# Convolution: a block's sum stays in one PSUM bank, ScalarE empties it; step tables of 16-bit numbers without assertions

**Profiler page.** The page is one execution under the profiler, slowest core; times in us unless marked ns, Lnnn a source line. Parts: engine busy times, 40 slices in busy tenths (PEclk is TensorE's granted clock), DMA queues, the critical chain, the costliest instruction groups (busy, mean ns, idle before and its releaser), DMA issues. The chain is left out here.

```text
span 4094.0 us, 70149 instructions
## 1 busy us (share of the span) xinstructions
PE 2623.6 (64%) x12933; PEld 1947.6 (48%) x12933; DVE 2811.0 (69%) x10920; ACT 1728.5 (42%) x5110; POOL 2500.2 (61%) x2263
## 2 busy tenths in 40 slices
PE   4966666666666665666623369983436666666898
PEld 3644444445455544454512234432225555555888
DVE  9866666666666666666569966668866666666998
ACT  0953333333333333333358854449950000000887
POOL 0037777777777777777757777757427644442343
PEclk9987777777777778777655579995557777777999
DMA  7013333333333333333345720445962222222576
GB/s 293 2 30 61 59 59 59 59 60 59 59 59 61 59 59 59 59 58 60 52 151 187 258 83 19 153 141 182 361 239 66 68 69 73 78 76 79 164 239 225
DMA packets 288077, 433.73 MB, mean 106 GB/s; under 512 B 58830, under 2 KB 135790, under 8 KB 284594
## 3 DMA queue, kind: packets, MB, share of 16 engines
q1 hardware_dynamic: 165232, 299.69, 21.9%
q0 software_dynamic: 106336, 106.13, 14.7%
q10 hardware_dynamic: 16354, 26.27, 1.8%
HBM read 253.23 MB, written 178.64 MB: 105 GB/s over the span
## 5 line engine op out<-in xcount | busy, mean ns | idle before, releaser
L763 POOL DMA_INDIRECT rows_in<-in_x_dram,index x782 | 770.5, 985 | 497.2 <-DVE index L822 255.7
L769 POOL DMA_INDIRECT table<-group,add_at x391 | 630.2, 1612 | 164.3 <-issue 153.7
L1750 PE MATMUL bank<-e_g,e_hot 128*128 x2344 | 456.2, 348 | 289.1 <-issue 142.5
L1684 POOL DMA_INDIRECT e_g<-g,e_order x391 | 372.8, 954 | 326.1 <-PE bank L1750 235.0
L1750 PEld LDWEIGHTS bank<-e_g,e_hot 128*128 128x128 f32 x2344 | 383.6, 244 | 361.9 <-issue 359.9
L1622 POOL DMA_INDIRECT order<-pair,order_at x391 | 374.5, 958 | 156.1 <-issue 131.0
L958 ACT ACTIVATE h<-rows_in,negmean 128x128 f32<-128x128 f32 (+1 forms) x782 | 249.8, 390 | 516.5 <-DVE negmean L841 513.4
L1056 PE MATMUL bank<-message,same 128*128 128x144 f32 (+1 forms) x782 | 184.6, 369 | 423.8 <-DVE message L910 423.8
L1040 PE MATMUL bank<-Wkv,hT 128*128 128x256 f32 (+1 forms) x782 | 357.3, 550 | 148.6 <-ACT hT L985 148.6
L1718 DVE SCALAR_TENSOR_TENSOR e_acc<-e_acc,keep,bank 128x256 f32 x586 | 276.6, 472 | 250.1 <-PE bank L1750 236.2
L829 DVE BATCH_NORM_STATS2 stat<-rows_in 128x6 f32<-128x128 f32 (+1 forms) x782 | 170.6, 280 | 349.9 <-DMA rows_in<-in_x_dram,index 349.9
(11 more groups left out here) (233 smaller groups left out, 7341.0 us busy)
## 6 DMA issues: line engine op xcount, KB each, us to landing
table<-a_zeros SPq DMA_DIRECT2D x26, 1084.5 KB
b_acc<-table SPq DMA_DIRECT2D x97, 288.0 KB
attr<-in_edge_attr_dram SPq DMA_DIRECT2D x195, 128.0 KB
b_xg<-in_x_dram SPq DMA_DIRECT2D x97, 256.0 KB, 2.6
d_xg<-in_x_dram SPq DMA_DIRECT2D x97, 256.0 KB
g<-d_g SPq DMA_DIRECT2D x97, 256.0 KB, 4.0
sums<-e_acc ACTq DMA_DIRECT2D x97, 256.0 KB
f_total<-sums SPq DMA_DIRECT2D x97, 256.0 KB
```

The costliest lines, as they stand in the source:

```text
L763: pool.indirect_dma_start(rows_in[0:s.rows, s.slot, j, end, :], None, x, bass.IndirectOffsetOnAxis(index[0:s.rows, s.slot, j, end:end + 1] ...
L769: pool.indirect_dma_start(table, bass.IndirectOffsetOnAxis(add_at[0:s.rows, s.slot, j:j + 1], 0), group[0:s.rows, s.slot, j, :], None, com ...
L1684: pool.indirect_dma_start(g[0:r, t % GR, :], None, k["g"], bass.IndirectOffsetOnAxis(order[0:r, t, 0:1], 0)).then_inc(landed[t % GR], 16)
L1750: last = pe.matmul(banks[i % 4][:, c * P:(c + 1) * P], hot[:, i % HR, c * P:(c + 1) * P], rows, start=True, stop=True)
```

**Starting point.**

- time, median of 3 runs: 4096.73 us (4096.47 to 4100.4)
- the profiled execution's own time: 4095.72 us
- its span in the profile: 4094.0 us
- first to last matmul start of the convolution (L1750): 3042.9 to 3768.9 us
- in it: PE busy with matmuls: 456.2 us, 2344 records
- in it: VectorE, hot (L1703) and addition (L1718): 251.1 and 276.6 us, 586 each
- in it: GpSimd, gathers (L1684): 372.8 us, 391
- in it: ScalarE: 0.0 us

**Task.**

```python
h = relu(layernorm(x))
h = h * (out_deg ** -0.5)[:, None]            # the kernel's table g
h_self = segment_sum(h[src], dst, num_segments=50000)   # the convolution stage: sums
...
rst = h_self @ W_self + h_inter @ W_inter
```

**Change tried.** VectorE's addition is gone. The PSUM banks are cleared by ScalarE; all matmuls of a block accumulate in one of four banks, chosen by a register; when a block's last matmul is done, ScalarE copies the bank to an SBUF buffer, clears the bank again, and stores two blocks at a time. The ring of one-hot matrices grows from 4 to 8. The tables hold 16-bit numbers, are read 8 at a time, and none has an assertion. TensorE reads four tables where it read two, VectorE one where it read three. The preparation makes the tables in the new form. The core of the diff:

```diff
@@ build
-            k["steps"] = mb("steps", [P, 5, SPAN], I32)
-            k["until"] = mb("until", [P, T + 1], I32)
-            k["finals"] = mb("finals", [P, B // 2], I32)
+            k["steps"] = mb("steps", [P, 5, SPAN], U16)
+            k["until"] = mb("until", [P, T + 1], U16)
+            k["finals"] = mb("finals", [P, 2 * P], U16)
...
@@ -1640,24 +1639,26 @@
         key = sb("key", [P, T])
         wide_i = sb("wide_i", [P, WIDE], I32)
         wide = sb("wide", [P, WIDE])
+        zeros = sb("zeros", [P, WIDE])
         g = sb("g", [P, GR, D])
         hot = sb("hot", [P, HR, WIDE])
         acc = sb("acc", [P, AR, WIDE])
         landed = [sem(f"landed{i}") for i in range(GR)]
-        order_landed, wide_made, key_ready, acc_clear, tiles_ready, held = (
-            sem("order_landed"), sem("wide_made"), sem("key_ready"), sem("acc_clear"), sem("tiles_ready"),
+        stored = [sem(f"stored{i}") for i in range(AR // 2)]
+        order_landed, wide_made, key_ready, zeros_ready, tiles_ready, held = (
+            sem("order_landed"), sem("wide_made"), sem("key_ready"), sem("zeros_ready"), sem("tiles_ready"),
             sem("held"))
-        hot_ready, grouped, added, stored, groups_free = (
-            sem("hot_ready"), sem("grouped"), sem("added"), sem("stored"), sem("groups_free"))
-        banks = k["bank"][0:4]
-        CHECKED = "the table holds numbers of tiles and blocks that prepare_stage has counted"
-
-        def loaded(eng, row, first, last, low, high, checked=False):
-
-            why = None if checked else CHECKED
+        hot_ready, grouped, acc_ready, banks_clear = (
+            sem("hot_ready"), sem("grouped"), sem("acc_ready"), sem("banks_clear"))
+        banks = k["banks"]
+        steps = k["steps"]
+        CHECKED = "the table holds numbers of tiles and blocks that prepare_stage has counted, 0 to 586"
+
+        def loaded(eng, row, first, last, low, high):
+
             return nc.values_load_multi_w_load_instructions(
                 row[0:1, first:last], engines=[eng.engine], min_val=low, max_val=high,
-                skip_runtime_bounds_check_because=why)[1]
+                skip_runtime_bounds_check_because=CHECKED)[1]
 
         with nc.Block() as block:
             @block.sync
@@ -1676,10 +1677,10 @@
                 for t in range(T):
                     r = P if t < ET else ER
                     if t >= GR:
-                        if t % 16 == 0:
-                            until = loaded(pool, k["until"], t - GR, min(t - GR + 16, T), 1, STEPS + 1, True)
-
-                        pool.wait_ge(grouped, until[t % 16])
+                        if t % 8 == 0:
+                            until = loaded(pool, k["until"], t - GR, min(t - GR + 8, T), 1, STEPS + 1)
+
+                        pool.wait_ge(grouped, until[t % 8])
                         pool.sem_inc(held, 1)
                     pool.indirect_dma_start(
                         g[0:r, t % GR, :], None, k["g"],
@@ -1687,68 +1688,64 @@
 
             @block.vector
             def _(dve):
-                dve.memset(acc[:, :, :], 0.0).then_inc(acc_clear, 1)
+                dve.memset(zeros[:, :], 0.0).then_inc(zeros_ready, 1)
                 dve.wait_ge(wide_made, 1)
                 dve.tensor_copy(wide[:, :], wide_i[:, :]).then_inc(key_ready, 1)
                 dve.wait_ge(order_landed, 16)
                 dve.tensor_copy(key[:, :], order[:, :, 1]).then_inc(key_ready, 1)
                 dve.wait_ge(key_ready, 2)
-                dve.wait_ge(acc_clear, 1)
-                for i in range(STEPS + 2):
-                    if i < STEPS:
-                        if i % 16 == 0:
-                            tile = loaded(dve, k["steps"][:, 0, :], i, min(i + 16, STEPS), 0, T - 1)
-                        if i >= HR:
-                            dve.wait_ge(grouped, i - HR + 1)
-                        dve.tensor_scalar(hot[:, i % HR, :], wide[:, :], key[:, bass.ds(tile[i % 16], 1)],
-                                          k["block_base"][:, i:i + 1], ALU.subtract, ALU.is_equal)\
-                            .then_inc(hot_ready, 1)
-                    a = i - 2
-                    if a < 0:
-                        continue
-                    if a % 16 == 0:
-                        slot = loaded(dve, k["steps"][:, 2, :], a, min(a + 16, STEPS), 0, AR - 1)
-                        need = loaded(dve, k["steps"][:, 4, :], a, min(a + 16, STEPS), 1, B // 2 + 1, True)
-                    dve.wait_ge(groups_free, need[a % 16])
-                    dve.sem_inc(held, 1)
-                    dve.wait_ge(grouped, a + 1)
-                    if a:
-                        dve.wait_ge(added, a)
-                    to = acc[:, bass.ds(slot[a % 16], 1), :].rearrange("p a n -> p (a n)")
-                    dve.scalar_tensor_tensor(to, to, k["keep"][:, a:a + 1], banks[a % 4][:, 0:WIDE],
-                                             ALU.mult, ALU.add).then_inc(added, 1)
+                for i in range(STEPS):
+                    if i % 8 == 0:
+                        tile = loaded(dve, steps[:, 0, :], i, min(i + 8, STEPS), 0, T - 1)
+                    if i >= HR:
+                        dve.wait_ge(grouped, i - HR + 1)
+                    dve.tensor_scalar(hot[:, i % HR, :], wide[:, :], key[:, bass.ds(tile[i % 8], 1)],
+                                      k["block_base"][:, i:i + 1], ALU.subtract, ALU.is_equal)\
+                        .then_inc(hot_ready, 1)
 
             @block.scalar
             def _(act):
-                act.sem_inc(groups_free, AR // 2)
-                for s in range(NG + 1):
-                    if s % 16 == 0:
-                        final = loaded(act, k["finals"], s, min(s + 16, NG + 1), 1, STEPS, True)
-                    a = s % (AR // 2)
-                    act.wait_ge(added, final[s % 16])
+                act.wait_ge(zeros_ready, 1)
+                for c in range(BR):
+                    act.activation(banks[:, c, 0:WIDE], zeros[:, :], ACT.Copy).then_inc(banks_clear, 1)
+                for b in range(B):
+                    s, a = b // 2, b // 2 % (AR // 2)
+                    if b % 8 == 0:
+                        final = loaded(act, k["finals"], b, min(b + 8, B), 1, STEPS)
+                    if b % 2 == 0 and s >= AR // 2:
+                        act.wait_ge(stored[a], 16 * (s // (AR // 2)))
+                    act.wait_ge(grouped, final[b % 8])
                     act.sem_inc(held, 1)
-                    rows, to = ((P, k["sums"][s * 512:s * 512 + 512, :]) if s < NG
-                                else (NR, k["sums"][P * NT:N, :]))
-                    act.dma_start(to.rearrange("(p t) d -> p (t d)", p=rows),
-                                  acc[0:rows, 2 * a:2 * a + 2, :].rearrange("p a n -> p (a n)"))\
-                        .then_inc(stored, 16)
-                    act.wait_ge(stored, 16 * (s + 1))
-                    act.sem_inc(groups_free, 1)
+                    act.activation(acc[:, b % AR, :], banks[:, b % BR, 0:WIDE], ACT.Copy).then_inc(acc_ready, 1)
+                    act.wait_ge(acc_ready, b + 1)
+                    act.activation(banks[:, b % BR, 0:WIDE], zeros[:, :], ACT.Copy).then_inc(banks_clear, 1)
+                    if b % 2:
+                        rows, to = ((P, k["sums"][s * 512:s * 512 + 512, :]) if s < NG
+                                    else (NR, k["sums"][P * NT:N, :]))
+                        act.dma_start(to.rearrange("(p t) d -> p (t d)", p=rows),
+                                      acc[0:rows, 2 * a:2 * a + 2, :].rearrange("p a n -> p (a n)"))\
+                            .then_inc(stored[a], 16)
+                for a in range(AR // 2):
+                    act.wait_ge(stored[a], 16 * len(range(a, NG + 1, AR // 2)))
 
             @block.tensor
             def _(pe):
                 for i in range(STEPS):
-                    if i % 16 == 0:
-                        slot = loaded(pe, k["steps"][:, 1, :], i, min(i + 16, STEPS), 0, GR - 1)
-                        need = loaded(pe, k["steps"][:, 3, :], i, min(i + 16, STEPS), 1, T + 1, True)
-                    pe.wait_ge(tiles_ready, need[i % 16])
+                    if i % 8 == 0:
+                        to = min(i + 8, STEPS)
+                        tiles = loaded(pe, steps[:, 1, :], i, to, 1, T)
+                        blocks = loaded(pe, steps[:, 2, :], i, to, 1, B)
+                        slot = loaded(pe, steps[:, 3, :], i, to, 0, GR - 1)
+                        bank = loaded(pe, steps[:, 4, :], i, to, 0, BR - 1)
+                    pe.wait_ge(tiles_ready, tiles[i % 8])
+                    pe.wait_ge(banks_clear, blocks[i % 8])
                     pe.wait_ge(hot_ready, i + 1)
-                    if i >= 4:
-                        pe.wait_ge(added, i - 3)
-                    rows = g[:, bass.ds(slot[i % 16], 1), :].rearrange("p a n -> p (a n)")
+                    rows = g[:, bass.ds(slot[i % 8], 1), :].rearrange("p a n -> p (a n)")
```

(47 more changed lines are left out.)

**Predicted.** TensorE was to bound the convolution at 74 batches of 7.3 us, 540 us, with GpSimd close at about 525; with the first gather's 20 us, about 605, 120 less than now. Expected 3975 us, range 3920 to 4050.

**Effect.** Run time went up by 3.2%.

| | before | after |
|---|---|---|
| time, median of 4 runs each | 4097.0 us (4096.47 to 4100.4) | 4228.29 us (4223.92 to 4229.91) |
| the profiled execution's span | 4094.0 us | 4225.4 us |
| convolution, first to last matmul start | 726.0 us | 855.1 us |
| in it: PE busy, PE idle | 456.2, 289.1 us | 435.8, 439.8 us |
| in it: VectorE busy | 527.7 us | 246.6 us |

The kernel after takes 1.0317 times as long as before, with a 95% interval of 1.0299 to 1.0335. The convolution grew by 129.1 us (3045.3 to 3900.4 us against 3042.9 to 3768.9), and the whole profiled span by 131.4 us: the loss lies in the stage that was changed. VectorE's work halved there, PE's matmuls got no slower in sum, and PE's idle time grew by 150.7 us. (Either idle time includes a wait of about 20 us ahead of the first matmul.)

What follows compares the result with a forecast made beforehand.

Steps and rivals of the forecast that it cites:

- the price of a number: TensorE's register loads: 0.05 to 0.08 us a bare number, so 32 numbers every 8 steps take 2 to 3 us.
- the step: TensorE's matmuls between stalls: 0.6 us a step, so a batch of 8 steps costs 8 x 0.6 + 2.5 = 7.3 us.
- GpSimd's gathers and the first filling: Convolution: GpSimd as second limit, about 525 us; with 16 tile buffers between and the first gather's 20 us, about 605 us.
- the assertions: TensorE's old 6.9 us stall, once in 16 steps: 16 assertions made about 4 us of it, which the change removes.
- The way to slower that was named: Stall goes with numbers loaded, not assertions: 74 batches stall 6.9 us each, convolution 904 us, kernel near 4275 us; slower 0.10.

**Why the prediction was wrong.**

**The main cause.** The kernel got 3.17% slower because a table of 16-bit numbers is slow to read into registers, and TensorE reads four of them every 8 steps. Eight 16-bit numbers take 1.92 us and eight 32-bit numbers 0.60 us. In each full batch of 8 steps TensorE's first matmul starts 0.30 to 0.33 us after the last of these reads has ended. With two of those four tables put back to 32 bits, and nothing else, the kernel ran at 0.9842 of the time of before, where the whole change ran at 1.0317. The old loop slows down with 16-bit tables too: to 1.0686 of its time with its assertions and to 1.0282 without any, though there it is in good part VectorE, reading three such tables, that TensorE waits for.

**The step that failed: the price of a number.** The forecast took 0.05 to 0.08 us for each number, read from VectorE's loads of before, and so 2 to 3 us for TensorE's 32 numbers. For the numbers that it was read from the price was right: sixteen 32-bit numbers took 1.11 us, 0.069 each. But those numbers had 32 bits, and the diff makes them 16. In 16 bits a number costs 1.92 / 8 = 0.24 us, so that 32 numbers take 7.7 us, of which a stall of 5.67 us is left on average: (439.8 - 20.1) / 74, from TensorE's idle time in the stage with the first wait of 20.1 us left out. The forecast had 2.5 us; the difference of 3.17 us in 74 batches is 235 us. The Trainium skill, "Runtime: NRT & Kernel Launch", section "Instruction fetch mechanics", gives about 200 ns per register for such loads, even in bulk; that page describes them as loads from HBM. The 16-bit tables here, in SBUF, come near that with 237 to 240 ns; the 32-bit tables do not, with 69 ns for each of 16 and 74 ns for each of 8. The page says nothing of the width.

**A second, smaller term: the step.** The forecast had 0.6 us for a step, 4.8 us for 8, where the kernel before showed 0.82 us at the low clock and 0.67 us at 1.00, with VectorE setting the pace. The matmuls took 435.8 / 74 = 5.89 us a batch, 81 us more in the stage. The granted clock bears on this. In the kernel after, most of this burst runs at 0.50 (1.2 GHz); the clock of 1.00 (2.4 GHz) comes only near its end and goes on into the stall, where it helps nobody:

```profile
core 0: us, PE busy (x) PEld busy (x) DVE busy (x) ACT busy (x) POOL busy (x), PEclk, DMA share, GB/s
3419.50:3423.50 4.00, 3.96 (x18) 3.97 (x19) 1.29 (x4) 0.77 (x2) 1.19 (x2) 0.50 0.08 20
3424.00:3425.40 1.40, 1.40 (x13) 1.21 (x11) 0.83 (x2) 0.77 (x2) 1.09 (x2) 1.00 0.16 47
3425.40:3430.60 5.20, 0.01 (x1) 0.00 (x0) 0.73 (x2) 0.77 (x2) 1.96 (x3) 1.00 0.29 90
```

A burst of 8 steps with a mean clock of 0.56 took 6.54 us. In the kernel with two wide tables a burst of 8 steps that ran at 1.00 throughout took 3.83 us, 0.48 us a step, so the forecast's 0.6 us lies between what the two clocks gave, and the bursts after were mostly at the lower.

The miss divides into these two: the forecast's 74 batches at 7.3 us are 540 us, and 540 + 235 + 81 = 856 us, where the stage took 855.1. That is a division and no test, since both terms are TensorE's idle and busy time in that same stage. The forecast had gone on to about 605 us, adding 65 us for GpSimd's gathers and the first filling. In the stage that did not come: the first wait lies ahead of its first matmul, and GpSimd waited 367.2 us for TensorE and was not the limit.

**What held: the assertions.** The forecast gave about 4 us of the old stall to 16 assertions. In the trace of before they stand one behind the other inside the stall, with the two reads ahead of them, and the matmuls begin at 3424.8 us, 0.3 us behind the last of them (TensorE's queue, operation and count: shortest/median/longest ns, first and last start):

```profile
L1658 PEldq FUSED_REGOPS  x16: 146/146/151, 3420.0 to 3424.3; - x16
L1658 PEldq SEQ_ASSERT  x16: 18/18/18, 3420.3 to 3424.5; - x16
...
L1658 PEldq TENSOR_LOAD <-steps x2: 1112/1264/1417, 3417.4 to 3418.9; - x2
```

From 3420.0 to 3424.3 us is 15 steps of 0.29 us, 4.6 us for all. Removing the assertions of all engines from the old loop with 16-bit tables saved 165.6 us, 4.5 us a batch, and TensorE's longest stall fell by 4.8 us. The change gained this and lost more: TensorE's reads for 16 steps went from 2 x 1.11 = 2.2 us to 8 x 1.92 = 15.4 us.

**The way to slower that was named** had the stall go with the numbers loaded and not with the assertions, at 6.9 us for each batch of 8 steps and 4275 us in all. Its end was 47 us too high and its reason half right: the stall does go with the numbers loaded, but the assertions did cost what was forecast. The stall came back because the numbers had become 3.2 times as dear (1.92 against 0.60 us for eight).

**Rivals.** That the count of reads does the harm is ruled out: the old loop reading 8 numbers instead of 16 at a time, twice the reads, took 1.0004 of the time of before, and the kernel with two wide tables makes as many reads as the one after. That the sum in the bank does it is ruled out as the main cause: the kernel with two wide tables has it too, and takes 1.6% less time than before.

**What stays open.** Why the narrow numbers are slower is not shown; the records give only the times. The kernel after with all tables in 32 bits and no assertions was not tried. So the value of the sum in the bank alone is not measured either; at the 665.0 us of the run with two wide tables two of TensorE's reads are still narrow.

**What to carry to other kernels.**

Look up the record of a register load (TENSOR_LOAD in the engine's queue) and price it by numbers and by their width before packing a table: here a table of half the bytes took three times as long to read, eight or sixteen numbers at a time. Where an engine is the one that all others wait for, each table that it reads is on the path. Width and assertions are two choices: the two tables put back to 32 bits had no assertion either. A price read from the kernel before holds for the form of the instruction that was read, and a diff that changes a type changes that form.

**What the hardware showed that was not expected.**

- Reading 16-bit numbers from SBUF into registers: 2 in 0.52 us, 8 in 1.92 us, 16 in 3.79 us on TensorE; 4 in 1.18 us on ScalarE. Of 32 bits: 2 in 0.53 us, 8 in 0.59 us, 10 in 1.08 us and 16 in 1.11 us on TensorE, so the wide reads grow in steps rather than evenly, and two numbers cost the same in either width.
- VectorE and GpSimd show the same: 8 narrow numbers in 2.09 and 2.06 us in the median, 8 wide ones in 0.60 and 0.57 us.
- The profile lists these reads in no engine's busy time. They appear as idle time with "issue", or with the name of a semaphore that does not set their end: 217.2 us of PE's wait in the kernel after stood under the count of landed tiles, though each of these stalls ended 0.30 to 0.33 us behind PE's last read.
